# Giving GpSimd the low parts of all 18 key tiles in the attention layer of a fused two-layer kernel

## The chip, the cores and the metric

The kernel runs on one core of one Trainium2 chip, as one program. The metric is the device time of one execution in microseconds. Engines are called as the profile calls them: PE (TensorE matmuls), PEld (TensorE weight loads, which overlap PE), DVE (VectorE), ACT (ScalarE), POOL (GpSimd) and SP (SyncE, which issues the DMAs here).

## What is computed

Layer 0 is a neighbourhood attention over 8 frames of 128 channels and 96x96 positions. Layer 1, where the change lies, is for each frame a non-local attention block with 64 inner channels:

```python
g_x = maxpool2(conv1x1(x, g_w, g_b))          # 2304 keys x 64
theta_x = conv1x1(x, theta_w, theta_b)        # 9216 queries x 64
phi_x = maxpool2(conv1x1(x, phi_w, phi_b))    # 64 x 2304 keys
f = einsum('bqc,bck->bqk', theta_x, phi_x)
y = einsum('bqk,bkc->bqc', softmax(f, axis=-1), g_x)
W_y = conv1x1(y, W_w, W_b)                    # 64 -> 128 channels, then batch norm
return batchnorm(W_y) + x
```

Data are float32; the kernel splits numbers in high and low parts where it multiplies in 16 bits.

## The kernel before, in words

`layer0` (with `rgb_fields` ahead of it) runs first and takes the first 2.3 ms. `layer1` follows. It takes the frames one after the other, and a frame in 18 chunks of 512 queries. A chunk is worked through in 18 key tiles of 128 keys. Every engine runs its own list of the same chunk and tile loop, written out (function `chunk` in each engine's block, driven by `chunk_loop`), and the engines meet at semaphores alone. For key tile `kt` of chunk `g`:

- **PE**: `scores` makes the logits of 128 keys by 512 queries in `st_ps` (two matmuls, L1162 and L1164; two buffers, so it waits for the exponential of two tiles before). Then come the one or two `max_scores` matmuls that this tile carries for the next chunk (L1136, 20 parts in all, spread over tiles 0 to 12, three buffers `mx_ps`; each waits until DVE has reduced the part three before). Then `values` for the tile `LAG` = 4 back (L1179): for each of four query groups a matmul with the high halves of the probabilities and one with `probs_low`, summed in `o_ps`. Tiles 0 to 3 take the last four tiles of the chunk before; tile 4 has no `values`; tile 5 first waits until DVE has emptied `o_ps` (`o_copied`) and then takes tiles 0 and 1. Besides: `turn_y` (L1187) at tile 7, `conv_out` (L1192, L1193) at 9, `conv_q` (L1127) at 11, `max_row` (L1158) at 15, and in chunks 3 to 14 of a frame `conv_kv` (L1143) of the next frame at tiles 14 and 16.
- **ACT**: the exponential of the tile from `st_ps` into `probs` (L1327, float32, a ring of `RING_P` = 6 buffers), and at certain tiles `take_y`, `take_z`, `take_q`, `take_max`.
- **Low part** (`low_parts`, L1026): `probs_low` = `probs` minus its own upper 16 bits, a subtraction of two operands that both lie in SBUF, 128x512, written in float16. `by_pool` sends tiles with `kt % 3 < POOL_LOW` to POOL and the others to DVE. With `POOL_LOW` = 2 POOL makes 12 of 18 and DVE makes tiles 2, 5, 8, 11, 14 and 17. PE's `values` waits for semaphore `low_pool` or `low_dve` accordingly.
- **DVE**, in the order of its list at tile `kt`: at tile 4 `divide` of the chunk before (L1444 copy of the low sums, L1446 reciprocal, L1449 sum, L1453 `y_sb` = sum times reciprocal, whose operands both lie in SBUF); then the low part of tile `kt - 1` where that is DVE's; then `reduce_max` of this tile's parts (L1427); at tile 8 `low_y` (L1459, after which `conv_out` may start); at 12 `low_q` (L1422); at 13 `finish_max`; at 16 `low_max` (L1437, after which the next chunk's first `scores` may start). In chunks 15 and 16 of a frame also `bias_v` (L1464), `bound_v` (L1469) and `factor_v`. After a frame's last chunk: `low_keys` (L1483, after the last `scores`), `divide`, `low_v`, `low_y`.
- **POOL**: the low parts of its tiles in order, and after tile 10 the `residual` of the chunk before (L1094, 128x512, float32, both operands in SBUF).

The lines that decide who makes a low part, and what `values` waits for:

```python
def by_pool(kt):
    return kt % 3 < POOL_LOW
...
if by_pool(kt):
    pe.wait_ge(low_pool, g * (KT * POOL_LOW // 3) + (kt // 3 * POOL_LOW + kt % 3 + 1))
else:
    pe.wait_ge(low_dve, ...)
```

Of the kernel before, what the change touches and what calls it, by code (L numbers as in the profile page):

```python
# [864 lines left out]
def layer1(nc, frames, x_dram, out_dram, g_w, g_b, theta_w, theta_b, phi_w, phi_b, W_w, W_b,  # L865
# [31 lines left out]
    VW = LO + CI  # L897
    LAG = 4
    RING_P = 6
    POOL_LOW = 2  # L900
    LIFT = 12 * math.log(2.0)
    V_RANGE = 2.0 ** 11
    ROW_HI, ROW_LO = CI, CI + 32
# [1 line left out]
    with ExitStack() as ctx:  # L905
# [114 lines left out]
        def by_pool(kt):  # L1020
            return kt % 3 < POOL_LOW

# [94 lines left out]
        def _(pe):  # L1117
# [49 lines left out]
            def values(kt, g):  # L1167
# [4 lines that stand above are left out]
                    pe.wait_ge(low_dve, g * (KT * (3 - POOL_LOW) // 3)  # L1172
                               + (kt // 3 * (3 - POOL_LOW) + kt % 3 - POOL_LOW + 1))
                for q in range(QT):
# [383 lines left out]
def program(nc, a, ident, mask, rgb_mask, out):  # L1558
    gr = nc.dram_tensor("rgb_fields_padded", (PW, PW, GR), F32).ap()
    g_rows = nc.dram_tensor("layer0_g", (HEIGHT, PW, FRAMES, 3 * CI), BF16).ap()  # L1560
    x1 = nc.dram_tensor("layer0_out", (FRAMES, CH, HEIGHT, WIDTH), F32).ap()
    p = "L0_conv_"
    nc.disable_value_cache = True
    rgb_fields(nc, a[p + "rgb"].rearrange("o c h w -> (o c) h w"), a[p + "rgb_g_w"], a[p + "rgb_g_b"],
               a[p + "rgb_theta_w"], a[p + "rgb_theta_b"], a[p + "cp_w"], ident, gr)
    layer0(nc, a["x"], gr, g_rows, x1, ident, mask, rgb_mask,
           *(a[p + n] for n in ("g_w", "g_b", "theta_w", "theta_b", "phi_w", "phi_b", "W_w", "W_b",
                                "rgb_phi_w", "rgb_phi_b", "rgb_W_w", "rgb_W_b", "cp_w")))
    p = "L1_conv_"
    layer1(nc, FRAMES, x1.rearrange("f c h w -> f c (h w)"), out.rearrange("f c h w -> f c (h w)"),  # L1570
           *(a[p + n] for n in ("g_w", "g_b", "theta_w", "theta_b", "phi_w", "phi_b", "W_w", "W_b",
                                "bn_gamma", "bn_beta", "bn_mean", "bn_var")), ident)
# [51 lines left out]
```

## Time and profile before

| what | value |
|---|---|
| median of 3 runs | 5800.75 us (5792.41 to 5818.28) |
| profiled execution, its own time | 5817.06 us |
| its span, first to last instruction | 5814.9 us |
| layer 1 in it | 3.43 ms, from about 2380 us to the end |
| busy over the whole span | PE 93%, PEld 67%, DVE 81%, ACT 60%, POOL 50% |
| mean granted TensorE clock | 0.978 |

Busy shares are means over two layers with different limits; layer 1 has to be read by itself. A busy PE is not PE at its peak, as matmuls are pipelined and their ends are modelled. Where the profile names a releaser, that is the engine whose semaphore came last by its records. Times below are in microseconds from the start of the span.

### The profile page before, as it was taken

The page shows a single profiled execution, that of the slowest core. Times are in us where ns is not written, and L with a number is a line of the kernel's source. Part 1 is how long each engine was busy: PE and PEld are TensorE (multiplying, and loading weights), DVE is VectorE, ACT ScalarE, POOL GpSimd, SP SyncE. Part 2 cuts the span into 40 slices and gives each one's busy share as a digit, 9 for nine tenths or more (in the row PEclk, how much of TensorE's full clock was granted, in tenths as well). Part 3 has the DMA queues.
Part 4 walks back from the last instruction along what each step waited for, and adds up shares of the span by engine and source line. Part 5 has one row for each costly group of instructions (what it writes and reads, how often), then busy time and mean ns, then how long its engine had stood idle before and what let it go on. Part 6 is the DMA issues. An engine that isn't in the chain of part 4 may idle for free.

```text
span 5814.9 us, 184085 instructions
## 1 busy us (share of the span) xinstructions
PE 5401.6 (93%) x76678; PEld 3885.0 (67%) x77246; DVE 4724.6 (81%) x9870; ACT 3476.9 (60%) x6699; POOL 2924.2 (50%) x3129
## 2 busy tenths in 40 slices
PE   4999999999999997899999999999999999999999
PEld 3666667667666665566666666666666666666666
DVE  2677667767776777799999999899899899889898
ACT  1666666666666665456656656656556556556556
POOL 1444434444443444356555556556556556555555
PEclk9999999999999999899999999999999999999999
DMA  5454554544545552100100100100100100100000
GB/s 124 103 111 103 106 107 108 115 102 107 113 103 106 111 115 72 59 12 12 45 12 12 45 12 14 45 12 12 45 12 12 45 12 14 45 12 12 12 12 14
DMA packets 608088, 326.71 MB, mean 56 GB/s; under 512 B 571707, under 2 KB 573161, under 8 KB 602985
## 3 DMA queue, kind: packets, MB, share of 16 engines
q1 hardware_dynamic: 607273, 314.98, 22.7%
q8 instruction: 616, 10.09, 0.8%
q14 instruction: 199, 1.63, 0.1%
HBM read 206.63 MB, written 108.28 MB: 54 GB/s over the span
## 4 chain that ended last, share of the span: by engine, by line
PE 32%; DVE 26%; issue 1%; ACT 1%; DMA 0%; SPq 0%; POOL 0%; POOLq 0%; ACTq 0%
DVE part_max L1427 15%; PE o_ps L1179 8%; PE st_ps L1164 7%; PE mx_ps L1136 5%; PE st_ps L1162 4%; DVE probs_low L1026 4%; PE mx_ps L1143 2%; PE m_ps L1127 2%; DVE y_sb L1453 2%; DVE y_hl L1459 2%; PE m_ps L1192 1%; PE m_ps L1158 1%; DVE o_sb L1449 1%; DVE o_sb L1444 1%; PE m_ps L1193 1%
## 5 line engine op out<-in xcount | busy, mean ns | idle before, releaser
L1026 POOL TENSOR_TENSOR probs_low<-probs 128x512 f16<-128x512 f32 x1728 | 1830.7, 1066 | 1437.0 <-ACT probs L1327 1415.9
L1327 ACT ACTIVATE probs<-st_ps 128x512 f32<-128x512 f32 x2592 | 1522.6, 594 | 880.3 <-PE st_ps L1164 859.8
L1427 DVE TENSOR_REDUCE part_max<-mx_ps 128x1 f32<-128x512 f32 (+1 forms) x2900 | 1670.6, 624 | 50.6 <-PE mx_ps L1136 44.4
L1164 PE MATMUL st_ps<-q_hl,k_hi 128*128 128x512 f32 x2592 | 1515.3, 585 | 1.5 <-DVE q_mx L1437 1.5
L1179 PE MATMUL o_ps<-v_t,probs 128*128 128x129 f16 x10368 | 1329.2, 223 | 2.6 <-DVE o_sb L1449 2.3
L1179 PEld LDWEIGHTS o_ps<-v_t,probs 128*128 128x128 bf16 x10368 | 930.1, 98 | 519.1 <-issue 357.5
L1179 PE MATMUL o_ps<-v_t,probs_low 128*128 128x65 f16 x10368 | 1028.3, 194 | 0.0
L840 POOL TENSOR_TENSOR probs_low<-probs 128x400 f16<-128x400 f32 x576 | 491.7, 854 | 952.6 <-ACT probs L675 952.6
L1136 PE MATMUL mx_ps<-k_hi,q_hl 128*128 128x512 f32 (+1 forms) x2720 | 888.9, 383 | 26.7 <-DVE part_max L1427 26.0
L1179 PEld LDWEIGHTS o_ps<-v_t,probs_low 128*128 128x128 f16 x10368 | 860.9, 99 | 43.1 <-issue 43.1
L1026 DVE TENSOR_TENSOR probs_low<-probs 128x512 f16<-128x512 f32 x864 | 812.5, 940 | 86.0 <-ACT probs L1327 81.5
L675 ACT ACTIVATE probs<-neg_s,lifted 128x400 f32<-128x400 f32 x576 | 359.9, 625 | 747.5 <-DVE lifted L759 747.3
L1162 PE MATMUL st_ps<-q_mx,k_lo 128*128 128x512 bf16 x2024 | 774.9, 383 | 5.7 <-DVE q_mx L1437 5.7
L1136 PEld LDWEIGHTS mx_ps<-k_hi,q_hl 128*128 128x128 f32 x2720 | 517.1, 190 | 215.4 <-DVE part_max L1427 114.1
L1164 PEld LDWEIGHTS st_ps<-q_hl,k_hi 128*128 128x128 f32 x2592 | 499.4, 193 | 50.8 <-issue 47.7
L472 PE MATMUL y_ps<-g_far,p_t 80*32 80x192 bf16 x11520 | 485.9, 250 | 46.4 <-ACT p_t L680 44.0
L461 PE MATMUL s_ps<-th,q_all 128*32 128x240 f32 (+1 forms) x9216 | 526.1, 347 | 2.8 <-ACT q_all L641 2.4
L756 DVE CUSTOM_DVE_ANT_0 neg_s<-s_ps,mask 128x400 f32<-128x400 f32 x576 | 329.0, 571 | 242.2 <-issue 132.4
L472 PE MATMUL y_ps<-g_far,p_t_low 80*32 80x128 bf16 x11520 | 466.4, 222 | 3.3 <-issue 3.3
L461 PEld LDWEIGHTS s_ps<-th,q_all 128*32 128x32 f32 x9216 | 245.3, 111 | 315.9 <-issue 219.1
L680 ACT COPY p_t<-t_high_ps 80x640 bf16<-80x640 bf16 x576 | 386.4, 671 | 14.2 <-PE t_high_ps L550 13.7
L472 PEld LDWEIGHTS y_ps<-g_far,p_t 80*32 80x32 bf16 x11520 | 336.3, 98 | 85.1 <-ACT p_t L680 78.3
(161 smaller groups left out, 8434.3 us busy)
## 6 DMA issues: line engine op xcount, KB each, us to landing
g_far<-layer_g SPq DMA_DIRECT2D x96, 720.0 KB, 6.8
x_lead<-in_x_dram SPq DMA_DIRECT2D x96, 384.0 KB, 6.0
x_row<-in_x_dram SPq DMA_DIRECT2D x96, 384.0 KB, 5.2
layer_out<-z_row SPq DMA_DIRECT2D x96, 384.0 KB, 6.7
x_sb<-layer_out SPq DMA_DIRECT2D x32, 1152.0 KB, 9.2
out_dram<-res SPq DMA_DIRECT2D x144, 256.0 KB, 2.0
layer_g<-g_parts SPq DMA_DIRECT2D x96, 288.0 KB, 2.6
gr_win<-rgb_fields_padded SPq DMA_DIRECT2D x480, 33.5 KB
```

The source lines that it names most:

```text
L461: mm = pe.matmul(s_ps[j * STRIP:(j + 1) * STRIP, ct % 2, at * KB:(at + n) * KB], q_all[:, u % R3, c0:c0 + STRIP_COLS, :].rearrange("p c f ...
L472: pe.matmul(y_ps[j * STRIP:(j + 1) * STRIP, 0:parts * CI], p[:, ct % 2, k, j * STRIP:(j + 1) * STRIP], g_far[:, slot, ct * NSTRIPS + j, 0: ...
L675: act.activation(probs[:, ct % RP, :], neg_s[:, ct % 2, :], ACT.Exp, bias=lifted[:, ct % 2:ct % 2 + 1], scale=-1.0, accum_out=sums[:, ct:c ...
L680: act.copy(p_t[:, par, :, :], th_ps[0:KB, 0:BLOCKS * P].rearrange("p (k q) -> p k q", q=P)).then_inc(t_act, 1)
L840: pool.tensor_tensor(probs_low[:, ct % RP, :], probs[:, ct % RP, :], high(probs[:, ct % RP, :]), ALU.subtract).then_inc(low_ready, 1)
L1026: eng.tensor_tensor(probs_low[:, kt % RING_P, :], probs[:, kt % RING_P, :], prob_high(kt), ALU.subtract).then_inc(done, 1)
L1136: pe.matmul(mx_ps[:, at % MX, 0:width], q_hl[:, u, (part // SUBS) * P:(part // SUBS + 1) * P], keys[:, key:key + width], start=True, stop= ...
L1162: pe.matmul(st_ps[:, kt % 2, :], k_lo[:, kt * P:(kt + 1) * P], q_mx[:, u, :], start=True, stop=False)
L1164: pe.matmul(st_ps[:, kt % 2, :], k_hi[:, kt * P:(kt + 1) * P], q_hl[:, u, :], start=False, stop=True).then_inc(st_done, 1)
L1179: mm = pe.matmul(out, part[:, q * P:(q + 1) * P], v, start=(kt == 0 and q % 2 == 0 and n == 0), stop=(kt == KT - 1 and n == 1), skip_group ...
L1327: act.activation(probs[:, kt % RING_P, :], st_ps[:, kt % 2, :], ACT.Exp).then_inc(exp_done, 1)
L1427: dve.tensor_reduce(part_max[:, part:part + 1], mx_ps[:, at % MX, 0:min(SUB, KEYS - part % SUBS * SUB)], AX.X, ALU.max).then_inc(mx_reduce ...
```

## The change

One constant in `layer1`. With 3, `by_pool` holds for every tile: POOL issues 18 low parts per chunk and DVE none; `values` waits on `low_pool` alone, counting 18 per chunk; `low_dve` is no longer raised. Order within each engine's list, buffers and all other waits stay. No DMA is added or moved.

```diff
     LAG = 4
     RING_P = 6
-    POOL_LOW = 2
+    POOL_LOW = 3
     LIFT = 12 * math.log(2.0)
```

## Rows read from the trace of the kernel before

**Rows 1.** Busy time in one middle chunk: stretch, length, PE, PEld, DVE, ACT, POOL, clock.
```profile
4280.58:4304.25 23.67, 23.12 (x217) 16.21 (x219) 21.46 (x36) 13.69 (x24) 13.68 (x14) 1.00 0.03 12
```

**Rows 2.** Waits from 2400 to 5700: waiter, releaser, us in total, times, longest.
```profile
PEld mx_ps L1136 <- DVE part_max L1427: 122.0, 298, 1.0
...
PEld m_ps L1192 <- DVE y_hl L1459: 72.7, 139, 2.0
```

**Rows 3.** Instructions of lines L1026 and L1453: least, median, most in ns.
```profile
L1026 POOL TENSOR_TENSOR probs_low<-probs x1728: 1033/1040/2239, 2384.0 to 5801.2; 128x512 f16<-128x512 f32 x192
...
L1026 DVE TENSOR_TENSOR probs_low<-probs x864: 670/1002/1577, 2387.5 to 5802.2; 128x512 f16<-128x512 f32 x173
...
L1453 DVE TENSOR_TENSOR y_sb<-o_sb,o_rec x144: 424/929/1253, 2409.8 to 5806.2; 128x256 f32<-128x256 f32 x144
```

**Rows 4.** Timeline of DVE in that chunk, tiles 2 to 9: start, us.
```profile
4284.38 0.68 DVE L1026 TENSOR_TENSOR probs_low<-probs 128x512 f16<-128x512 f32 x1
4284.98 1.01 DVE L1427 TENSOR_REDUCE part_max<-mx_ps 128x1 f32<-128x256 f32 x2
...
4286.81 0.93 DVE L1453 TENSOR_TENSOR y_sb<-o_sb,o_rec 128x256 f32<-128x256 f32 x1
4287.66 1.87 DVE L1427 TENSOR_REDUCE part_max<-mx_ps 128x1 f32<-128x512 f32 x3
4289.46 1.00 DVE L1026 TENSOR_TENSOR probs_low<-probs 128x512 f16<-128x512 f32 x1
4290.39 2.21 DVE L1427 TENSOR_REDUCE part_max<-mx_ps 128x1 f32<-128x256 f32 x4
4292.62 0.74 DVE L1459 SCALAR_TENSOR_TENSOR y_hl<-m_ps,v_unscale,y_hl 64x512 fp32r<-64x512 f32 x1
```

**Rows 5.** Timeline of PE, PEld and ACT in the same chunk.
```profile
4284.39 0.51 PE L1136 MATMUL mx_ps<-k_hi,q_hl 128*128 128x256 f32 x2
...
4288.39 0.19 PEld L1136 LDWEIGHTS mx_ps<-k_hi,q_hl 128*128 128x128 f32 x1 [0.65 <-DVE part_max L1427]
4288.40 0.39 PE L1136 MATMUL mx_ps<-k_hi,q_hl 128*128 128x256 f32 x1 [0.23 <-DVE part_max L1427]
...
4290.93 0.68 ACT L1313 ACTIVATE y_hl<-m_ps,v_unscale 64x512 fp32r<-64x512 f32 x1 [0.71 <-PE m_ps L1187]
...
4291.18 0.40 PE L1136 MATMUL mx_ps<-k_hi,q_hl 128*128 128x512 f32 x1
...
4293.42 0.50 PE L1192 MATMUL m_ps<-y_hl,w_out_hi 128*128 128x512 f32 x1 [0.32 <-DVE y_hl L1459]
```

**Rows 6.** Timeline of POOL in the same chunk: tile 4, then tile 10 onward.
```profile
4286.42 1.04 POOL L1026 TENSOR_TENSOR probs_low<-probs 128x512 f16<-128x512 f32 x1
...
4296.53 1.26 POOL L1094 TENSOR_TENSOR res<-z_sb,x_sb 128x512 f32<-128x512 f32 x1
4299.31 2.04 POOL L1026 TENSOR_TENSOR probs_low<-probs 128x512 f16<-128x512 f32 x2 [1.51 <-ACT probs L1327]
```

**Rows 7.** Timeline where POOL makes four in a row while DVE makes two.
```profile
4564.47 4.66 POOL L1026 TENSOR_TENSOR probs_low<-probs 128x512 f16<-128x512 f32 x4 [1.50 <-ACT probs L1327]
...
4565.73 1.32 DVE L1026 TENSOR_TENSOR probs_low<-probs 128x512 f16<-128x512 f32 x1 [0.29 <-ACT probs L1327]
```

**Rows 8.** Timeline of chunk 15 of a frame: DVE, and ACT's row maximum.
```profile
4038.33 1.42 DVE L1026 TENSOR_TENSOR probs_low<-probs 128x512 f16<-128x512 f32 x1
4039.78 0.68 DVE L1437 SCALAR_TENSOR_TENSOR q_mx<-m_ps,q_mx 1x512 bf16<-1x512 f32 x1
...
4038.22 0.68 ACT L1308 ACTIVATE q_mx<-m_ps,lift 1x512 bf16<-1x512 f32 x1 [0.21 <-PE m_ps L1158]
```

**Rows 9.** A frame's end: timeline of DVE and PE; last line, the chain.
```profile
4088.94 2.60 DVE L1483 SCALAR_TENSOR_TENSOR k_lo<-kv_raw,cols,k_next 64x2304 bf16<-64x2304 f32 x1
...
4087.09 0.58 PE L1164 MATMUL st_ps<-q_hl,k_hi 128*128 128x512 f32 x1
...
4088.12 1.87 PE o_ps L1179 x40
```

## The prediction

> **What bounds the kernel now.** I read layer 1 only, since the change leaves layer 0 alone, and there one middle chunk, as its pattern repeats: 144 chunks in 3.43 ms are 23.8 us each. The busy times of such a chunk [rows 1] show PE at 23.12 of 23.67 us, DVE at 21.46 and POOL at 13.68. So PE is nearly always at work, DVE is close behind it, and POOL has 10 us free. A busy PE may still be stretched, so the second view is that of the waits [rows 2]. PE's weight loads stand still for DVE at two main places: before the maximum matmuls, 122.0 us over some 139 chunks (the buffer has not been reduced yet), and before `conv_out`, 72.7 us (`y_hl` is not there yet). The reader is to see that DVE lengthens PE's path by some 1.4 us per chunk at most, though six low parts keep DVE busy for far longer. What the change can win is those waits, not the busy time that it takes off DVE.
>
> The third view is of durations [rows 3]. POOL's low part takes 1.04 us in the median, and that hardly varies. DVE's takes 0.67 at the least, 1.00 in the median and 1.58 at the most. The rows of a stretch explain the spread [rows 7]: DVE's starts at 4565.73 in the middle of four by POOL and takes 1.32, and the four take 4.66 where four alone take 4.16. Each waits for the other. The other DVE instruction with both operands in SBUF does the same: `y_sb` takes 0.42 alone and 0.93 in the median.
>
> **The change, part by part.** *Taken off DVE:* six low parts per chunk, at the least 6 x 0.67 = 4.0 us, in the median 6.0. DVE falls to some 15.5 of 23.7 us. *Put on POOL:* 6 x 1.04 = 6.2 us, so 13.68 + 6.2 = 19.9 us of a chunk. Neither sum is a term of the time: POOL's work lies beside PE's as long as it comes in time, and DVE's counts only where PE waits for it. So I go through the places.
>
> *Tiles 2 to 6, no gain.* DVE's low part of tile 2 starts at 4284.38 and holds back two reductions that then start at 4284.98 [rows 4]. The matmul for the first starts at 4284.39 and its shape takes up to 0.39 [rows 5], so without the low part the reductions, `divide` and `y_sb` all move up by 0.2 to 0.3 us: `y_sb` would start at about 4286.55 rather than 4286.81. But POOL starts its low part of tile 4 at 4286.42 and is done at 4287.46 [rows 6]. Today `y_sb` ends at 4287.74, 0.28 after POOL's, and by the rows it would end there again, with 1.2 us instead of 0.93, like the 1.25 that is the most of its row [rows 3]. The reductions behind it (4287.66) then stay where they are, and so does PE's wait for the first of them (0.23 us of PE, 0.65 of the weight loads, at 4288.4 [rows 5]). I take 0 here; the margin by which POOL is first is 0.1 us, so this is the weakest step. The other end is a rival below.
>
> *Tiles 7 to 9, 0.31 us.* Behind the three reductions DVE makes the low part of tile 5 (4289.46, 1.00 us), then four reductions up to 4292.60, then `y_hl` at 4292.62; `conv_out` starts at 4293.42 [rows 4, 5]. Without the low part the first three of the four are done as soon as their matmuls are, and the last is the one bound: its matmul runs from 4291.18 for 0.40, its reduction then takes 0.67, so `y_hl` starts at about 4292.30. ACT's half of `y_hl` is ready at 4291.61 and is no bound. `y_hl` takes 0.74 and the hand-over 0.06, and `conv_out` starts at 4293.11: 0.31 earlier. PE idles 0.32 there itself and its weight loads 0.47 [72.7 us by 139 in rows 2], so all of it is time of PE's path, and no more than 0.47 could be. The bounds are 0 and 0.47. The place is in 17 chunks of a frame: 17 x 0.31 = 5.3 us.
>
> *Chunk 15, 0.85 us per frame.* There DVE's low part of tile 14 (1.42 us, stretched) ends at 4039.75 and `low_max` starts at 4039.78, while ACT's half was ready at 4038.90 [rows 8]. The next chunk's first `scores` waits for it. It can move up by 0.85.
>
> *A frame's end, 1.2 us.* `low_keys` (2.60 us) starts at 4088.94, after the low part of tile 17; the last `scores` that it waits for ends at 4087.67 [rows 9]. It can start at 4087.7 and end at 4090.3. `divide` behind it also needs the last `values`, which end at 4089.99, so it moves up by the whole 1.2. POOL's low part of tile 17 would end about 0.35 later than DVE's does, which the 0.3 between 4089.99 and 4090.3 just about covers; without that cover the term falls to about 1.1.
>
> *POOL's queue.* Tile 2's low part fits before tile 3's, and so on, except behind the residual. That ends at 4297.79; then tile 11 follows at once, tile 12 at 4299.31 as now, and tiles 13, 14 and 15 in a row at 1.02 each end by 4303.4, by which time the queue is nearly dry again [rows 6]. PE takes tile 14, done by 4302.4, only in the next chunk (from 4304.25 on [rows 1]) and tile 15 one tile later, so about 1.8 us is left. In the chunks without `conv_kv` PE is there sooner by two matmuls, and the reserve is thin but not gone. This reserve hides the moved work, which costs nothing while it lasts. No DMA moves. SP's store waits for the residual, which still follows tile 10; nothing on PE's path waits for it before the next chunk.
>
> The sum per frame is 5.3 + 0.85 + 1.2 = 7.4 us, over 8 frames 59 us. The profiled execution takes 5817.06 us around a span of 5814.9, 16 us over the median of the runs, so it would come to 5758 and the median 5800.75 to 5742 us, 1.0% less.
>
> **The rivals.** *First, more: `y_sb` gets in ahead of POOL.* If it starts 0.1 us sooner, or POOL's tile 4 a little later, `y_sb` takes 0.42 from 4286.55 and the reductions start some 0.7 earlier. PE's wait at tile 6 goes, between 0.23 and 0.65 us [rows 5]; with 0.5 in 16 chunks of a frame that is 64 us more: 5678. For it: where POOL has run late, tile 3's may be the one in the way, which ends before tile 4's. Against it: the order of starts above.
>
> *Second, little.* If a new wait for POOL takes back what `conv_out` gives (the thin reserve in tiles 12 to 17), only the last two terms are left, 2.05 x 8 = 16 us: 5784, which is no change.
>
> *Third, slower, by the lock on `y_sb`.* Today POOL pauses after tile 4, because tile 5 is DVE's. Then tile 5 follows at once. If POOL's next instruction goes ahead of the waiting `y_sb`, that ends one low part, 1.04 us, later, the reductions with it, and PE waits as much longer at tile 6. 1.04 x 16 x 8 = 133 us, less the 59: 5875. It decides at the end of one POOL instruction when both want the next turn. Against it: DVE's low part of 4565.73 ended 1.32 later, long before the four of POOL did at 4569.13 [rows 7].
> The Trainium skill, SBUF — State Buffer, section Who interferes with whom, says that a DVE instruction with two SBUF inputs and a GpSimd instruction that reads SBUF exclude each other for a whole instruction, the first to start going first; this trace agrees with 0.42 against 0.93 to 1.25 for `y_sb`, and by a mere sharing of bandwidth `y_sb` would instead keep its 0.93 and the first place would win some 0.25.
>
> *Fourth, slower, by POOL's pace.* POOL has a chunk's 23.67 us for 18 low parts and a residual of 1.26, so it becomes the bound once a low part takes over 1.245. At the residual's own 1.26, the nearest row of the same shape, a chunk takes 18 x 1.26 + 1.26 = 23.94, 0.27 more: 39 us over 144 chunks, 5840. Against it: the median of 1.04 with a least of 1.03, and what stretched POOL's, DVE's own low parts, is gone.
> The Trainium skill, GPSIMD Engine Reference, section Key points, says that DVE is about twice as fast at elementwise work; on DVE's 0.67 that would be an estimate of 1.34, a chunk of 25.4 us and a slower kernel, but the trace has 1.04, which is 1.55 times, and decides.
>
> **How the numbers follow.** My forecast has 0.50, the first rival 0.23, the second 0.17, the third 0.05 and the fourth 0.05. Half a per cent, which is about what a measurement of this kernel can tell from no change, is 29 us: below 5772 is faster, above 5830 slower. The forecast and the first rival are faster but for a part of the forecast's lower bound (`conv_out` at a third of its 0.31), which I put at 0.03: faster 0.70, same 0.21, slower 0.09. The range reaches from the first rival, with 5 us for its own spread, to the second with as much: 5672 to 5790. It leaves out both slower rivals and what lies beyond the ends. The forecast's own range is 5720 (0.47 at `conv_out`) to 5771 (0.10).
>
> **What would show it.** Right: in a middle chunk `conv_out` starts about 0.3 us earlier after tile 7 and the chunk takes 23.35 us; `y_sb` takes about 1.2 us; POOL is busy for near 20 us and its low parts stay at 1.04; DVE falls to about 15.5 us; `low_keys` follows the last `scores`. Wrong: `y_sb` at 0.42 and PE's wait at tile 6 gone (first rival), `values` waiting for POOL in tiles 12 to 17 (second), `y_sb` at 2 us (third), or low parts of POOL well over 1.04 (fourth).

## The result, and the profile after

| | before | after |
|---|---|---|
| median of 4 runs each | 5804.69 us (5792.41 to 5818.28) | 5718.19 us (5694.95 to 5734.76) |
| profiled execution | 5817.06 us, span 5814.9 | 5734.76 us, span 5732.7 |

The ratio is 0.9848, with a 95% interval of 0.9806 to 0.9889: 1.5% faster, 86.5 us between the medians. The forecast was 5742 (1.0%), with a range of 5672 to 5790. The spans of the two profiled executions differ by 82.2 us. Layer 1, from the first weight load of `scores` to the end, takes 3432.7 us before and 3354.5 after, 78.2 less. The other 4 us lie in layer 0, whose length varied by up to 38 us between the executions shown here. Small differences are therefore read from layer 1 alone.

The page of the kernel after, its busy times and its chain of waits:

```profile
PE 5364.8 (94%) x77246; PEld 3886.4 (68%) x77246; DVE 4077.5 (71%) x9006; ACT 3476.5 (61%) x6699; POOL 3778.8 (66%) x3993
...
PE 52%; DVE 6%; issue 1%; POOL 1%; ACT 0%; DMA 0%; SPq 0%; POOLq 0%; ACTq 0%
```

DVE falls from 81% to 71% of the span and POOL rises from 50% to 66%. DVE's share of the chain falls from 26% to 6%. The middle chunk that answers to [rows 1], in the view of windows:

```profile
4232.76:4256.09 23.33, 22.93 (x221) 16.20 (x219) 17.23 (x30) 13.68 (x24) 19.78 (x20) 1.00 0.03 12
```

The chunk is 0.34 us shorter, though DVE is busy for 4.2 us less. POOL's 19.78 is what was forecast (19.9). The waits, to set beside [rows 2]:

```profile
PEld o_ps L1179 <- POOL probs_low L1026: 165.6, 594, 2.3
...
PEld mx_ps L1136 <- DVE part_max L1427: 106.8, 273, 0.8
...
PEld m_ps L1192 <- DVE y_hl L1459: 38.4, 142, 2.0
...
PE o_ps L1179 <- POOL probs_low L1026: 14.8, 7, 2.1
```

The wait for `y_hl` has halved (72.7 to 38.4), that for the reductions has hardly moved (122.0 to 106.8). The last line is new: seven times in this stretch, once at each frame's end, PE itself stands 2.1 us for POOL. The instructions, to set beside [rows 3]:

```profile
L1026 POOL TENSOR_TENSOR probs_low<-probs x2592: 1032/1040/3320, 2379.9 to 5719.0; 128x512 f16<-128x512 f32 x200
...
L1453 DVE TENSOR_TENSOR y_sb<-o_sb,o_rec x144: 424/1106/1107, 2405.4 to 5723.9; 128x256 f32<-128x256 f32 x144
```

POOL's median stays at 1.04, but its longest rises from 2.24 to 3.32 us; `y_sb` is longer, 1.11 for 0.93.

**Where the time went, tile by tile.** PE goes through 18 tiles per chunk, and each tile's `scores` begins with a weight load of L1164. The difference between successive starts is PE's step at that tile. The table has the median of each step over the 8 frames (of a frame's last step, over the 7 that another frame follows), in us, worked out from the two traces:

```
                    before   after   of which
chunk 0              21.05   20.91   tile 5 -0.37, tile 2 +0.24
chunks 1-3, sum      68.59   65.87   each: tile 5 -0.13, tile 6 -0.46, tile 9 -0.28, tile 11 -0.05
chunks 4-14, each    23.67   23.33   tile 5 -0.13, tile 6 +0.13, tile 9 -0.28, tile 11 -0.05
chunk 15             22.79   21.49   tile 17 -0.85, tile 11 -0.33, tile 5 -0.10
chunk 16             23.02   21.73   tile 5 -0.60, tile 9 -0.48, tile 6 -0.10
chunk 17 and end     32.97   32.50   tile 6 -0.81, tile 11 -0.34, tile 5 -0.19, end +0.87
frame               428.8   419.2
```

A frame is 9.6 us shorter; times 8 that is 77 of the 78.2 us. Chunk 0's step at tile 2 differs by some tenths between frames and executions of any of these kernels and is not read.

The 0.33 at tile 11 of chunks 15 and 17 can be read from the trace of the kernel before. In chunk 15, timelines of DVE and of PE's weight loads:

```profile
4029.77 1.58 DVE L1026 TENSOR_TENSOR probs_low<-probs 128x512 f16<-128x512 f32 x1
...
4032.00 0.52 PEld L1136 LDWEIGHTS mx_ps<-k_hi,q_hl 128*128 128x128 f32 x2 [0.39 <-DVE part_max L1427]
```

DVE's low part of tile 8 starts together with one of POOL's and takes 1.58. The reductions behind it come late, and a weight load at tile 11 waits 0.39 for one of them; after, that wait is gone. No run put tile 8's low part back alone.

*The middle chunk*, timelines of DVE and PE, to set beside [rows 4] and [rows 5]:

```profile
4237.82 0.41 DVE L1444 COPY o_sb<-o_ps 128x256 f32<-128x256 f32 x1
...
4238.81 1.11 DVE L1453 TENSOR_TENSOR y_sb<-o_sb,o_rec 128x256 f32<-128x256 f32 x1
4239.84 3.48 DVE L1427 TENSOR_REDUCE part_max<-mx_ps 128x1 f32<-128x512 f32 x6
4243.78 0.69 DVE L1427 TENSOR_REDUCE part_max<-mx_ps 128x1 f32<-128x512 f32 x1 [0.46 <-PE mx_ps L1136]
4244.50 0.74 DVE L1459 SCALAR_TENSOR_TENSOR y_hl<-m_ps,v_unscale,y_hl 64x512 fp32r<-64x512 f32 x1
...
4240.57 0.38 PE L1136 MATMUL mx_ps<-k_hi,q_hl 128*128 128x256 f32 x1 [0.36 <-DVE part_max L1427]
...
4245.30 0.50 PE L1192 MATMUL m_ps<-y_hl,w_out_hi 128*128 128x512 f32 x1
```

The two stretches where DVE made low parts of tiles 2 and 5 are gone, and the reduction ahead of `y_hl` now waits for its own matmul. `conv_out` comes 12.54 us after the chunk's start, 12.84 before. But `y_sb`, though it starts earlier in its chunk, takes 1.11, and the matmul behind it still waits for a reduction. POOL's part in that, with early chunk 2 of the same frame beside it:

```profile
4238.59 1.04 POOL L1026 TENSOR_TENSOR probs_low<-probs 128x512 f16<-128x512 f32 x1
4239.59 1.22 POOL L1026 TENSOR_TENSOR probs_low<-probs 128x512 f16<-128x512 f32 x1
...
4100.38 1.04 POOL L1026 TENSOR_TENSOR probs_low<-probs 128x512 f16<-128x512 f32 x1
4101.19 0.52 DVE L1453 TENSOR_TENSOR y_sb<-o_sb,o_rec 128x256 f32<-128x256 f32 x1
4101.38 1.22 POOL L1026 TENSOR_TENSOR probs_low<-probs 128x512 f16<-128x512 f32 x1
```

In the middle chunk POOL's tile 4 starts at 4238.59, 0.22 ahead of `y_sb`, which is done 0.29 after POOL is. In chunk 2 POOL has run late, so it is tile 3's low part (4100.38) that is in the way; it ends 0.23 after `y_sb` starts, and `y_sb` takes 0.52. In both, the POOL instruction behind `y_sb` is stretched to 1.22. The median of `y_sb` over the frames is 0.52 in chunks 1 to 3 and 1.11 in each of chunks 4 to 14.

*A frame's end*, timelines of DVE, POOL and PE, to set beside [rows 9]:

```profile
4043.97 3.09 DVE L1483 SCALAR_TENSOR_TENSOR k_lo<-kv_raw,cols,k_next 64x2304 bf16<-64x2304 f32 x1 [0.34 <-PE st_ps L1164]
4048.58 0.42 DVE L1444 COPY o_sb<-o_ps 128x256 f32<-128x256 f32 x1 [1.52 <-PE o_ps L1179]
...
4044.64 3.32 POOL L1026 TENSOR_TENSOR probs_low<-probs 128x512 f16<-128x512 f32 x1
...
4048.01 0.23 PE L1179 MATMUL o_ps<-v_t,probs 128*128 128x129 f16 x1 [2.12 <-POOL probs_low L1026]
```

`low_keys` follows the last `scores`, as foreseen. It waits for POOL's tile 16 (3.09 us for 2.60), and POOL's tile 17 then waits for it (3.32 for 1.04). The last `values` need tile 17, and `divide` needs the last `values`.

### The profile page after: what moved, and what is told of

It is laid out like the page before. It is cut to its first block, busy times and chain, and to the rows that moved or that the text cites. A ratio compares the mean times of both kernels' runs of the same rounds, so it can differ in the third digit from the quotient of the medians.

```text
span 5732.7 us, 184653 instructions
## 1 busy us (share of the span) xinstructions
PE 5364.8 (94%) x77246; PEld 3886.4 (68%) x77246; DVE 4077.5 (71%) x9006; ACT 3476.5 (61%) x6699; POOL 3778.8 (66%) x3993
## 4 chain that ended last, share of the span: by engine, by line
PE 52%; DVE 6%; issue 1%; POOL 1%; ACT 0%; DMA 0%; SPq 0%; POOLq 0%; ACTq 0%
PE o_ps L1179 15%; PE mx_ps L1136 10%; PE st_ps L1164 9%; PE st_ps L1162 9%; DVE part_max L1427 3%; PE mx_ps L1143 2%; PE m_ps L1127 2%; DVE y_sb L1453 2%; PE m_ps L1192 1%; PE m_ps L1187 1%; PE m_ps L1158 1%; DVE o_sb L1449 1%; POOL probs_low L1026 1%; PE m_ps L1193 1%; DVE o_sb L1444 1%
## 5 line engine op out<-in xcount | busy, mean ns | idle before, releaser
L1026 POOL TENSOR_TENSOR probs_low<-probs 128x512 f16<-128x512 f32 x2592 | 2691.8, 1060 | 526.2 <-ACT probs L1327 481.6
L1427 DVE TENSOR_REDUCE part_max<-mx_ps 128x1 f32<-128x512 f32 (+1 forms) x2900 | 1723.4, 632 | 540.3 <-PE mx_ps L1136 534.8
L1164 PE MATMUL st_ps<-q_hl,k_hi 128*128 128x512 f32 x2592 | 1515.3, 585 | 0.0
L1162 PE MATMUL st_ps<-q_mx,k_lo 128*128 128x512 bf16 x2592 | 991.7, 383 | 1.5 <-DVE q_mx L1437 1.5
L1136 PE MATMUL mx_ps<-k_hi,q_hl 128*128 128x512 f32 (+1 forms) x2720 | 874.8, 379 | 31.9 <-DVE part_max L1427 31.9
L1164 PEld LDWEIGHTS st_ps<-q_hl,k_hi 128*128 128x128 f32 x2592 | 498.9, 192 | 50.9 <-issue 47.7
L472 PEld LDWEIGHTS y_ps<-g_far,p_t_low 80*32 80x32 f16 x11520 | 339.3, 99 | 12.0 <-issue 0.8
```

The costliest lines, as they stand in the source:

```text
L472: pe.matmul(y_ps[j * STRIP:(j + 1) * STRIP, 0:parts * CI], p[:, ct % 2, k, j * STRIP:(j + 1) * STRIP], g_far[:, slot, ct * NSTRIPS + j, 0: ...
L1026: eng.tensor_tensor(probs_low[:, kt % RING_P, :], probs[:, kt % RING_P, :], prob_high(kt), ALU.subtract).then_inc(done, 1)
L1136: pe.matmul(mx_ps[:, at % MX, 0:width], q_hl[:, u, (part // SUBS) * P:(part // SUBS + 1) * P], keys[:, key:key + width], start=True, stop= ...
L1162: pe.matmul(st_ps[:, kt % 2, :], k_lo[:, kt * P:(kt + 1) * P], q_mx[:, u, :], start=True, stop=False)
L1164: pe.matmul(st_ps[:, kt % 2, :], k_hi[:, kt * P:(kt + 1) * P], q_hl[:, u, :], start=False, stop=True).then_inc(st_done, 1)
L1427: dve.tensor_reduce(part_max[:, part:part + 1], mx_ps[:, at % MX, 0:min(SUB, KEYS - part % SUBS * SUB)], AX.X, ALU.max).then_inc(mx_reduce ...
```

## The experiments

The theory: `y_sb` decides at tile 6, by which POOL instruction is in the way when it starts; tile 5's low part on DVE was what delayed `conv_out`; and at the frame's end POOL's tile 17 and `low_keys` exclude each other. The rivals: DVE is quicker merely because it does less, wherever; and POOL's new pace takes something back all along the chunk. Frames below are sums of PE's median steps, as in the table; after has 419.2.

**Tile 5's low part back on DVE alone.** In this and the next experiment `values` counts each maker's own tiles.

```diff
-            return kt % 3 < POOL_LOW
+            return kt not in (5,)
```

> Only the low part of tile 5 goes back to DVE; POOL makes the other 17. Theory (the place counts, not DVE's load): conv_out is late again, tile 9's step of PE goes from 1.93 to 2.21 us in the middle chunks, a middle chunk takes 23.6 instead of 23.33 us, and the kernel is 30 to 40 us slower than the changed one. Rival (what counts is how much work is off DVE): one sixth of the 86 us comes back, 14 us, spread over the chunk.

5764.97 us; ratio to before 0.9935 (0.9911 to 0.996), so it lies between before and after. The frame takes 423.6 us, 4.4 more than after. It lies at tiles 8 and 9 (4.7; chunk 0's step at tile 2 takes 0.5 of it back, and the rest is small). Layer 1 is 39 us longer than after, within the expected 30 to 40. In a middle chunk tile 9's step goes from 1.93 to 2.08, half of the way back to 2.21. In chunks 1 to 3 and 17 tiles 8 and 9 lose about 0.74 together, in chunk 16 nothing (0.01). The first two kinds of place stand in DVE's timeline, chunk 2 first:

```profile
4118.42 1.46 DVE L1026 TENSOR_TENSOR probs_low<-probs 128x512 f16<-128x512 f32 x1
...
4258.82 0.87 DVE L1026 TENSOR_TENSOR probs_low<-probs 128x512 f16<-128x512 f32 x1
```

The low part costs most where POOL makes one at the same moment (1.46), and less in a middle chunk (0.87, where its row has 0.67 at the least). So the place is shown for chunks 1 to 14: putting back one of the six low parts, tile 5's, costs about half of what the whole change wins. It costs more in chunks 1 to 3 and 17 than the change had won at tile 9 there (0.28 and nothing), as POOL now makes a low part at the same moment. The size in a middle chunk is off by half: the low part starts as far into the chunk as before (8.90 us, 8.88 in [rows 4]) but takes 0.87 instead of 1.00, so `y_hl` comes 0.11 earlier than before.

**Tile 17's low part back on DVE alone.**

```diff
-            return kt % 3 < POOL_LOW
+            return kt not in (17,)
```

> Only the low part of tile 17 goes back to DVE. Theory: at a frame's end POOL no longer stands behind low_keys for the two shared operands; the step after the last scores goes from 10.3 back to about 9.4 us, 7 us over 8 frames. Against that POOL's queue is one instruction shorter at a chunk's start, so in chunks 1 to 3 of a frame tile 4 (not 3) is again the one in y_sb's way, and tile 6's step there goes from 0.97 to 1.4 to 1.56: up to 14 us lost. Sum: within 10 us of the changed kernel. Rival (chunks 1 to 3 gained because DVE has no low parts there, not by the order of starts): those chunks keep 0.97 and the kernel gains 7 us.

5733.2 us; ratio 0.9882 (0.9849 to 0.9915); frame 420.0. Two effects cancel. The frame's end is 1.30 us shorter. Tile 6's step is back at 1.56 in chunks 1 to 3 (0.97 after), and chunk 16 loses 0.95. Chunks 4 to 14 do not change. So one low part less at a chunk's end brings POOL forward far enough in the next chunk that `y_sb` meets tile 4's rather than tile 3's: POOL being late is what made chunks 1 to 3 faster.

**`low_keys` behind `low_y` at the frame's end.**

```diff
-                low_keys(b + 2)
...
+                low_keys(b + 2)
```

(It moves from the front of DVE's work at the frame's end to its back.)

> All low parts on POOL; at a frame's end low_keys comes last on DVE instead of first. Theory (low_keys, with two operands in SBUF, holds POOL's tile 17 back for its whole length): POOL's tile 17 takes 1.04 instead of 3.3 us, the last values come 2.2 us sooner, the next frame's first scores then wait for low_keys itself and start about 0.9 us sooner: 7 us in all. Rival (POOL is slow there for another reason, such as ACT's or PE's traffic): tile 17 stays at about 3.3 us and the frame's end gets longer by low_keys' 2.6 us, 20 us slower.

5716.07 us; ratio 0.9864 (0.9827 to 0.9901). The frame's last step is 0.85 us shorter than after, every other step is unchanged; frame 418.2. DVE's and POOL's timelines there:

```profile
4022.65 0.43 DVE L1444 COPY o_sb<-o_ps 128x256 f32<-128x256 f32 x1 [2.75 <-PE o_ps L1179]
...
4026.31 2.61 DVE L1483 SCALAR_TENSOR_TENSOR k_lo<-kv_raw,cols,k_next 64x2304 bf16<-64x2304 f32 x1
...
4019.89 2.07 POOL L1026 TENSOR_TENSOR probs_low<-probs 128x512 f16<-128x512 f32 x2 [0.62 <-ACT probs L1327]
```

Apart from each other, both have their own time again: 2.61, and 2.07 for POOL's tiles 16 and 17 together. The 0.85 is shown in the trace; in the total time, 8 x 0.85 = 7 us can't be told from none.

**POOL lets `y_sb` go first.** Ahead of tile 4's low part POOL waits for `y_sb`.

```diff
+                    if kt == 4 and not first:
+                        pool.wait_ge(y_ready, g)
```

> All low parts on POOL; POOL waits before tile 4 until y_sb of the chunk before is done. Theory (y_sb loses a race of 0.1 to 0.2 us for the shared operand path in chunks 4 to 14 and PE pays for it at tile 6): y_sb takes 0.42 in every chunk, tile 6's step goes from 1.56 to about 0.97 us in chunks 4 to 14, a middle chunk takes 22.75 us, the kernel 0.59 x 11 x 8 = 52 us less, about 5665. Rival (the wait at tile 6 comes from the reductions as such): the chunk stays at 23.3, or POOL's delay of 0.7 us reaches PE's values and it gets longer.

5667.63 us; ratio 0.9773 (0.9742 to 0.9804). Tile 6's step in chunks 4 to 14 falls from 1.56 to 0.93, chunks 1 to 3 stay; frame 412.2. In the views of durations and windows:

```profile
L1455 DVE TENSOR_TENSOR y_sb<-o_sb,o_rec x144: 424/427/816, 2392.9 to 5654.6; 128x256 f32<-128x256 f32 x144
...
4189.01:4211.69 22.68, 22.65 (x220) 16.20 (x218) 16.57 (x30) 13.70 (x24) 19.55 (x20) 1.00 0.03 12
```

`y_sb` is at its least, and POOL makes the same low parts, later by a wait and no worse. The order of starts at that one place was worth about 0.65 us per chunk.

**The last two together.**

> The two repairs together: POOL waits for y_sb before tile 4, and low_keys comes last at a frame's end. Theory: they are at different places, so 0.6 us in each of 11 chunks and 0.85 us per frame add up, 53 + 7 = 60 us less than the changed kernel, about 5658. Rival (a shorter chunk shifts POOL's queue so that one eats the other): no more than the 51 us of the first alone.

5678.4 us; ratio 0.9792 (0.9755 to 0.9828). By steps the two add up: middle chunk 22.69, frame's end 0.85 shorter, frame 411.1. In total time it is not told apart from POOL's wait alone; in its profiled execution layer 0 ended 14 us later, at 2379.6 us instead of 2365.8. So the expected gain in time was missed.

**`low_y` ahead of tile 8's reductions**, on top of both.

```diff
+                    if kt == 8 and not first:
+                        low_y(g - 1)
...
-                    if kt == 8 and not first:
-                        low_y(g - 1)
```

> As with both repairs, and DVE does low_y at tile 8 ahead of the reduction of that tile's part. Theory: PE's last wait for DVE, 0.2 us at tile 9 because y_hl stands behind that reduction, goes: tile 9's step falls from 1.93 to about 1.75 in 17 chunks of a frame, 24 us less than with both repairs. Rival (low_y then waits for ACT's half in front of the reduction, and the maximum matmuls wait for the buffer at tile 10): no gain, or some 0.3 us lost at tile 10.

5638.75 us; ratio 0.9705 (0.9675 to 0.9734). It is faster than both kernels: 2.9% below the one before, about 1.4% below the one after by the two medians. Tile 9's step falls from 1.93 to 1.68 and tile 10 gives nothing back; frame 406.5. The window of its middle chunk shows PE with no idle time left; the step gains 0.25 where about 0.18 was expected:

```profile
4197.35:4219.79 22.44, 22.44 (x217) 16.15 (x219) 16.48 (x30) 13.70 (x24) 19.55 (x20) 1.00 0.03 12
```

**Nobody makes the six.** POOL makes its old 12 and DVE none; for the other six tiles of a chunk the low parts are left out (they are zero), and `values` waits for the exponential alone.

```diff
-            return kt % 3 < POOL_LOW
+            return kt % 3 < 2
...
-                    if kt > 0 and not by_pool(kt - 1):
-                        low_parts(dve, kt - 1, g, low_dve)
```

> Every third low part is left out altogether: POOL makes 12, DVE none, and the third tiles are multiplied with zeros as low part. Theory (POOL's six more cost nothing of themselves in a middle chunk): a middle chunk stays at 23.33 us as with all 18 on POOL, with tile 6's step at 1.56, since POOL's tile 4 is in y_sb's way just the same; chunks 1 to 3 lose 0.6 us each as with tile 17 on DVE, a frame's end gains 1 to 2 us; total within 15 us of the changed kernel. Rival (the work moved to POOL is not hidden): a middle chunk falls well under 23.2 us.

5747.29 us; ratio 0.9896 (0.9858 to 0.9934), 29 us above after's 5718, where 15 at most was expected. Its layer 1, however, takes 3355.3 us, as after's 3354.5, and its frame 418.97 beside 419.17. Its windows row:

```profile
4240.82:4264.18 23.36, 22.96 (x216) 16.20 (x218) 17.25 (x30) 13.70 (x24) 13.67 (x14) 1.00 0.03 12
```

So POOL's six more, 6.1 us of it, cost a middle chunk nothing. Outside the middle they do two things that cancel: without them chunks 1 to 3 are 0.59 longer each (`y_sb` meets tile 4's again), and the frame's end 2.05 shorter.

**Six products more on POOL.** Ahead of each third low part POOL multiplies the same tile into a scratch buffer, 24 instructions of the shape per chunk. It asks what happens when POOL is never ahead.

```diff
+                    if kt % 3 == 2:
...
+                        pool.tensor_tensor(more_low[:, :], probs[:, kt % RING_P, :], more_low[:, :],
+                                           ALU.mult).then_inc(more_done, 1)
```

> POOL gets six more operations of 128x512 per chunk (a product with a tile of zeros in float16, into that tile), ahead of the low parts of every third tile; no other engine waits for them. Theory (POOL's pace is the next bound, reached when what it does in a chunk exceeds the chunk): 24 x 1.04 + 1.26 = 26.2 us, so a middle chunk takes 26.2 to 26.5 instead of 23.33 us and the kernel about 6130. Rival (POOL's spans overlap, and its real pace is better than they show): a middle chunk stays under 25 us.

6860.14 us in one run (5828.71 for the kernel before beside it). A middle chunk takes 31.47 us, neither what the pace gave (26.2) nor the rival's (below 25). POOL is not even the bound, as the windows row shows: it works for 842.83 us of 1000. Then the durations, and DVE's and POOL's timelines at one `y_sb`:

```profile
3000.00:4000.00 1000.00, 796.02 (x6983) 559.44 (x6984) 734.43 (x971) 458.89 (x760) 842.83 (x806) 0.90 0.04 14
...
L1462 DVE TENSOR_TENSOR y_sb<-o_sb,o_rec x144: 424/7392/7886, 2404.4 to 6849.2; 128x256 f32<-128x256 f32 x144
...
4518.94 7.39 DVE L1462 TENSOR_TENSOR y_sb<-o_sb,o_rec 128x256 f32<-128x256 f32 x1
...
4518.79 1.16 POOL L1107 TENSOR_TENSOR more_low<-probs,more_low 128x512 f16<-128x512 f32 x1
4519.91 3.03 POOL L1028 TENSOR_TENSOR probs_low<-probs 128x512 f16<-128x512 f32 x3
4522.90 1.15 POOL L1107 TENSOR_TENSOR more_low<-probs,more_low 128x512 f16<-128x512 f32 x1
4524.01 2.04 POOL L1028 TENSOR_TENSOR probs_low<-probs 128x512 f16<-128x512 f32 x2
```

`y_sb` waits through seven POOL instructions in a row and ends 0.28 after POOL pauses. While it waits DVE reduces nothing, PE stands, and ACT gives POOL no new tile: tile 6's step is 8.35 us. The next matmul comes after 6.61 us without one, and from 4526.30 to 4530.50 the granted clock is 0.50 (1.2 GHz), so tile 7's step takes 3.04 beside 1.75 in after. These two steps make up nearly all of the 8.1 us by which the chunk is longer. This is the prediction's third rival, at several times the size, in a kernel whose POOL is further behind than the change leaves it.

**The same with POOL's wait for `y_sb`.**

> The 24 operations of POOL as in the run before, and POOL waits before tile 4 until y_sb is done. Theory (the 5 us of a middle chunk beyond POOL's own 26.2 came from y_sb, which got no turn for 7.4 us while POOL ran without a pause): y_sb falls to 0.4 to 1.2 us and a middle chunk to 26.2 to 27 us, the kernel to about 6150. Rival (POOL's late low parts alone make PE's chunk that long, through the values four tiles back): a middle chunk stays near 31 us.

6375.66 us in one run; a middle chunk of 26.85, as the pace gives, with POOL busy for 945 us of 1000. The median of `y_sb` was expected near 0.4 to 1.2 and is not:

```profile
L1464 DVE TENSOR_TENSOR y_sb<-o_sb,o_rec x144: 424/3323/3774, 2413.7 to 6364.7; 128x256 f32<-128x256 f32 x144
```

It still sits out what POOL has left ahead of tile 4. The wait limits how long `y_sb` is passed over; it doesn't end it.

## Why the prediction was right or wrong

**What bounds it: right.** PE's path is what counts, and DVE only where PE waits. DVE lost 4.2 us per middle chunk and PE 0.34. The forecast of DVE's own busy time (15.5) missed, 17.23: the six low parts were priced at the median of their row, 6.0 us together, while those of that chunk add up to 5.50 by their records, which overlap with their neighbours'. It was no term of the sum.

**`conv_out`, 17 x 0.31 = 5.3 us per frame: right in place, a little over-sized.** It is 0.28 in chunks 1 to 14, 0.48 in chunk 16 and nothing in chunks 15 and 17, 4.4 in all. Tile 5 back on DVE shows the place for chunks 1 to 14. In chunk 16 that costs nothing: there `y_sb` already starts 0.86 earlier in the chunk than before, as two low parts ahead of it are gone from DVE too. One of them, tile 17's of the chunk before, costs 0.95 when it is put back, but at tiles 1, 2 and 6, so no run tests the 0.48 at tile 9.

**Tiles 2 to 6, 0 us: right in 11 of 17 chunks, and there by the reason given.** POOL's tile 4 starts 0.2 ahead of `y_sb`, which ends 0.29 behind it; tile 5's step gives 0.13 and tile 6's takes it back. In chunks 1 to 3 the first rival happened, by the very condition named with it (POOL late, tile 3's in the way), and tile 6 won 0.46. The prediction took one middle chunk's order of starts for all chunks, though it knew that chunks without `conv_kv` run differently. Over a frame tiles 5 and 6 give 3.95 us, of which chunks 1 to 3 have 1.8 and chunks 16 and 17 another 1.7, and tile 11, which the sum didn't have, 1.3.

**Chunk 15, 0.85: right**, 0.85.

**A frame's end, 1.2: the step that failed.** It is 0.87 us longer, not 1.2 shorter. The prediction did see that POOL's tile 17 would end later, and priced that at 0.35 with 0.3 of cover. It overlooked that `low_keys`, moved up, falls on that low part: it too takes both tensors from SBUF, and excludes POOL for its 2.6 us, as the prediction had noted of `y_sb` and of DVE's low parts. Tile 17's low part took 3.32 us, eight times out of eight; `low_keys` at the back of the list gave 0.85 of it back, and leaving that low part out, with five others of the chunk, gave 2.05.

**POOL's pace: right.** 1.04 in the median; leaving six low parts out changes a middle chunk by 0.02 us. What the prediction named as the sign of its second rival did appear: PE's weight loads now wait for POOL at tiles 13, 15 and 17, 73 us in all by the trace, where before it was 2. Its cost did not: a middle chunk's steps at tiles 12 to 17 are the same to 0.02 us. So the waits in `values` (165.6 us, 47.7 before) hide beside PE's matmuls but for the frame's end.

**The sum.** Forecast 7.4 us per frame, measured 9.6: 4.4 at `conv_out`, 0.85 at chunk 15, 3.95 at tiles 5 and 6, 1.3 at tile 11, less 0.87 at the end. The two gains that were left out are larger than the step that failed; that the total came near is in part luck.

**The third rival, 133 us slower:** it did not happen, but the prediction's ground against it was weak. That one DVE instruction got in among four of POOL's doesn't carry over to a POOL with a backlog, as the 7.39 us show.
The Trainium skill, SBUF — State Buffer, section Who interferes with whom, has the two exclude each other for a whole instruction, the first to start going first. The 1.11 of `y_sb`, the 3.09 of `low_keys` and POOL's 3.32 agree. In the kernel with 24, `y_sb` starts by its record at 4518.94, and six POOL instructions that started later ended before it: there the measurement differs and decides.

**Left open:** why `y_sb` gets its turn after one POOL instruction in the changed kernel, with the next one at hand, and not for seven in the kernel with 24. POOL's backlog differs between them, but it can't be all: in chunks 1 to 15 of the kernel with 24, 108 of the 120 `y_sb` take over 7 us and 12 take 0.66 to 1.28, with two or three low parts waiting for POOL in either case. Of tile 11's 1.3 us, the 0.05 in each of chunks 1 to 14 was not traced.

## What to carry to other kernels

Work moved off a busy engine is worth only the waits that ended on it, so go through them place by place, and through every kind of chunk: first, middle and last, since the order of starts differs. Where two engines exclude each other, list every instruction with that property near the moved work, not only the one on which you noticed it, and ask which starts first. Where a short instruction on the critical path loses such a race, make the other engine wait for it at that one place: here that took 56.5 us off layer 1 (3354.5 to 3297.9) and lost nothing elsewhere.

## What the runs showed that was not expected

An instruction of DVE that waits for POOL can be passed over by a whole run of POOL's: in the kernels with 24 `y_sb` takes 7.39 us for 0.42 of work in the one, and 3.32 behind a shorter run in the other. And it isn't only DVE instructions with two tensors in SBUF. `v_f` in chunk 15, a `tensor_scalar` with one 64x2304 operand and a column of scalars, holds POOL too. In the kernel after, timelines of DVE and POOL:

```profile
3996.63 1.42 DVE L1464 TENSOR_SCALAR v_f<-kv_raw,cols 64x2304 f32<-64x2304 f32 x1
...
3995.73 3.22 POOL L1026 TENSOR_TENSOR probs_low<-probs 128x512 f16<-128x512 f32 x2 [0.46 <-ACT probs L1327]
```

POOL's two low parts would take 2.04; the second starts 0.09 behind `v_f` and takes 2.23, in all eight frames. The same pair is in all eight frames of the kernel before: it is the 2.24 that [rows 3] has as POOL's longest. It costs PE nothing there: its steps at tiles 14 to 17 are the same, to 0.01 us, as in chunk 16, which has no `v_f`.
